# Residual scaling moved to VectorE, and work reordered at three handovers of a two-block graph attention kernel

## What was changed

The residual's scale and bias become one VectorE operation in PSUM for each half and tile; the four bias matmuls, the four ScalarE scalings and what prepared the bias rows are gone. The second half's weights are transposed one chunk sooner, and its aggregate starts one chunk sooner. In conv2 the matmuls of tile 0 are put in an order in which the 512-column piece ends ahead of two 256-column matmuls, and those of tile 1 take the low weights last. One of two matmuls on zeros after the transposes of x1's first tile is dropped. VectorE's statistics of a biased half are taken in a call of their own. At the end, the second tile's last sums stay in PSUM, and two output writes become one.

```diff
@@ GpSimd @@
-            pool.memset(bias_pick[:, :].bitcast(F32), 0.0).then_inc(pick_set, 1)
-            ...
-                pool.tensor_tensor(row, rows_hc[32:33, 3, half_at * HW:(half_at + 1) * HW], row.bitcast(F32),
-                                   ALU.subtract).then_inc(bias_row_done, 1)
@@ ScalarE @@
-            for half_at in range(2):
-                act.activation(bias_rows[half_at], rows_hc[0:BIAS_ROWS, 3, half_at * HW:(half_at + 1) * HW], ACT.Copy)\
-                   .then_inc(bias_row_hi, 1)
-                act.activation(of, of, ACT.Copy, scale=rstd0[:, i:i + 1]).then_inc(r_scaled, 1)
-            residual_scale(0, 0)
             chunks_hi(21, 24)
             weights_hi(A_GAT1B)
-            residual_scale(0, 1)
             chunks_hi(24, 27)
-            residual_scale(1, 0)
             h1_hi(0, 0)
-            residual_scale(1, 1)
             chunks_hi(27, 30)
@@ TensorE, aggregate_conv2 @@
-                    part(i, 1, pT_hi, h_hi, False, False)
-                    part(i, 1, pT_lo, h_hi, False, False)
-                    pe.wait_ge(h_lo0_done, before(A_CONV2) + NT + 1)
-                    part(i, 1, pT_hi, h_lo, False, True)
+                piece(0, 0, 1, pT_hi, h_hi)
+                piece(0, 0, 1, pT_lo, h_hi)
+                piece(1, 0, 1, pT_hi, h_hi)
+                pe.wait_ge(h_lo0_done, before(A_CONV2) + NT + 1)
+                piece(0, 0, 1, pT_hi, h_lo, final=True)
+                piece(1, 0, 1, pT_lo, h_hi)
+                piece(1, 0, 1, pT_hi, h_lo, final=True)
+                pe.wait_ge(wt_hi_done, NT)
+                both(1, 0, pT_hi, h_hi, first=True)
+                both(1, 0, pT_hi, h_lo)
+                both(1, 1, pT_hi, h_hi)
+                both(1, 1, pT_hi, h_lo)
+                pe.wait_ge(wt_lo_done, NT)
+                both(1, 0, pT_lo, h_hi)
+                both(1, 1, pT_lo, h_hi, final=True)
@@ TensorE, block 1 @@
-            keep_warm(2, PROJ)
+            keep_warm(1, PROJ)
-            def residual_bias(part, i):
-                pe.matmul(ps[:, to:to + HW], bias_pick[:, :], bias_rows[part],
-                          start=False, stop=True, skip_group_check=True).then_inc(r_done, 1)
                     if i == 1 and q["k"] == 0:
                         aggregate_half(A_GAT1A)
+                    if i == 1 and q["k"] == KD - 1:
+                        weights(A_GAT1B)
                     last = wide_product(q, 4 * BANK, i)
-            weights(A_GAT1B)
             for i in range(NT):
                 for q in wr1b:
-                    if i == 0 and q["k"] == 3:
+                    if i == 0 and q["k"] == 2:
                         aggregate_half(A_GAT1B)
-                    if i == 0 and q["k"] == 5:
-                        residual_bias(0, 0)
-                        residual_bias(0, 1)
                     if i == 1 and q["k"] == 2:
                         transpose_h1(0, 0)
-                    if i == 1 and q["k"] == 4:
-                        residual_bias(1, 0)
             ...
-                if q["k"] == 3:
-                    residual_bias(1, 1)
@@ VectorE @@
+            def residual(half_at, i):
+                if i == 0:
+                    dve.wait_ge(r_product, half_at + 1)
+                else:
+                    dve.wait_ge(chunk_used, plan[(3 + half_at) * KD - 1]["n"] + 1)
+                r = residual_at(half_at, i)
+                dve.scalar_tensor_tensor(r, r, rstd0[:, i:i + 1], rows_hc[:, 3, columns(half_at)], ALU.mult, ALU.add)\
+                   .then_inc(r_done, 1)
             biased_half(0, 0)
+            half_stats(0, 0)
             weigh(A_GAT1B, 0)
             weigh(A_GAT1B, 1)
             inverse_sums(A_GAT1B)
             biased_half(0, 1)
             weights_lo(A_GAT1B)
+            half_stats(0, 1)
+            residual(0, 0)
+            residual(0, 1)
             biased_half(1, 0)
+            half_stats(1, 0)
             ...
             h1_add(0, 1)
+            h1_scale(1, 1)
+            residual(1, 0)
+            h1_lo(0, 1)
             h1_add(1, 0)
-            h1_scale(1, 1)
-            h1_lo(0, 1)
+            residual(1, 1)
             h1_add(1, 1)
@@ VectorE, the end @@
-            dve.tensor_tensor(y[1][:, N:D], ps[:, R2_AT + D + N:R2_AT + 2 * D], y[1][:, N:D], ALU.add)\
-               .then_inc(r2_added, 1)
+            own_cols = ps[:, R2_AT + D + N:R2_AT + 2 * D]
+            dve.tensor_tensor(own_cols, own_cols, y[1][:, N:D], ALU.add).then_inc(r2_added, 1)
             ...
-            for cols, t in ((slice(N, D // 2), y[1][:, N:D // 2]), (slice(0, N), last_cols)):
-                dve.tensor_scalar(x_sb[:, 1, cols], t, mv[:, 1, 0:1], rstd[:, 1:2],
-                                  ALU.subtract, ALU.mult).then_inc(out_ready, 1)
+            dve.tensor_scalar(x_sb[:, 1, OUT_HALVES[0]], sums[:, OUT_HALVES[0]], mv[:, 1, 0:1], rstd[:, 1:2],
+                              ALU.subtract, ALU.mult).then_inc(out_ready, 1)
```

More of the change, by code:

```diff
@@ L186, in build_gnn @@
         half = sb("half", [P, 1])
-        bias_pick = sb("bias_pick", [P, P], F32R)
         hot_homes = [t.bitcast(BF16) for t in (am[:].rearrange("p a b c -> p (a b c)"),
@@ L335, in build_gnn @@
         eps_done = sem("eps_done")
-        pick_set = sem("pick_set")
-        bias_row_hi = sem("bias_row_hi")
-        bias_row_done = sem("bias_row_done")
         r_done = sem("r_done")
@@ L350, in build_gnn @@
         r_product = sem("r_product")
-        r_scaled = sem("r_scaled")
         tile0_done = sem("tile0_done")
@@ L526, in pair @@
             return slice(c, c + 1)
-        BIAS_ROWS = P
-        bias_rows = [t[0:BIAS_ROWS, 6:8, :].rearrange("p k n -> p (k n)") for t in (zT_hi, zT_lo)]
         def x1T_part(t, i, part):
@@ L557, in build_gnn @@
         ON_ACT = [(3, 0)]
-        R_ORDER = [(0, 0), (0, 1), (1, 0), (1, 1)]
         WT_AT = [2 * BANK, BANK + N]
@@ L651, in _ @@
             sp.dma_start(out[0:P, :], x_sb[:, 0, :]).then_inc(stored, 16)
-            sp.wait_ge(out_ready, 2)
+            sp.wait_ge(out_ready, 1)
             sp.dma_start(out[P:N, OUT_HALVES[0]], x_sb[:, 1, OUT_HALVES[0]]).then_inc(stored, 16)
@@ L714, in _ @@
             split_lo(pool, PHASES - 1, LATE[1])
-            pool.wait_ge(*lo_count(PHASES - 1, LATE[1]))
-            pool.wait_ge(bias_row_hi, 2)
-            for half_at in range(2):
-                row = bias_rows[half_at][32:33, :]
-                if half_at > 0:
-                    pool.wait_ge(bias_row_done, half_at)
-                pool.tensor_tensor(row, rows_hc[32:33, 3, half_at * HW:(half_at + 1) * HW], row.bitcast(F32),
-                                   ALU.subtract).then_inc(bias_row_done, 1)
-            pool.wait_ge(bias_row_done, 2)
             def inverse_root(n, i):
@@ L1470, in aggregate_conv2 @@
             def aggregate_conv2():
[L1472 to L1484, removed]
-                        pe.wait_ge(h_lo0_done, before(A_CONV2) + NT + 1)
[L1486 to L1492, removed]
-                    part(i, 1, pT_hi, h_hi, False, False)
-                    part(i, 1, pT_lo, h_hi, False, False)
-                    pe.wait_ge(h_lo0_done, before(A_CONV2) + NT + 1)
-                    part(i, 1, pT_hi, h_lo, False, True)
+                def piece(n, i, j, weights_part, features, first=False, final=False):
+                    lo, hi = NAT_PIECES[n]
+                    done = pe.matmul(ps[:, NAT_AT[i] + lo:NAT_AT[i] + hi], weights_part[:, 0, j, i * P:(i + 1) * P],
+                                     feat(features, A_CONV2, j)[:, lo:hi], start=first, stop=final)
+                    if final:
+                        done.then_inc(conv2_done, 1)
@@ new lines, in both @@
+                def both(*of, **more):
+                    for n in range(2):
+                        piece(n, *of, **more)
+                pe.wait_ge(wt_hi_done, 1)
+                pe.wait_ge(h_hi_part, 1)
+                pe.wait_ge(h_hi_done, before(A_CONV2) + 1)
+                both(0, 0, pT_hi, h_hi, first=True)
+                pe.wait_ge(h_lo0_done, before(A_CONV2) + 1)
+                both(0, 0, pT_hi, h_lo)
+                pe.wait_ge(wt_lo_done, 1)
+                both(0, 0, pT_lo, h_hi)
@@ new lines, in aggregate_conv2 @@
+                pe.wait_ge(h_hi_part, NT)
+                pe.wait_ge(h_hi_done, before(A_CONV2) + NT)
+                piece(0, 0, 1, pT_hi, h_hi)
[6 more added lines that the diff above has]
+                pe.wait_ge(wt_hi_done, NT)
@@ L2108, in biased_half, with half_stats @@
                                              ALU.mult, ALU.add).then_inc(biased, 1)
+            def half_stats(half_at, i):
                 dve.wait_ge(biased, HH * (BIASED.index((half_at, i)) + 1))
-                dve.bn_stats(group_stats(1, i, half_at), y1).then_inc(stats_done, 1)
+                dve.bn_stats(group_stats(1, i, half_at), y1_at(half_at, i)).then_inc(stats_done, 1)
             BIASED = [(0, 0), (0, 1), (1, 0), (1, 1)]
```

(25 more changed lines are left out.)

## What the kernel has to compute

```python
# block 0: 8 heads of 768 columns, ELU, then one head (conv2)
x = layernorm(x + gat(elu(gat(x, W1, 8 heads)), W2, 1 head))
# block 1: 4 heads of 256 columns, then one head of 768
h0 = x
h = gat(x, W1, heads=4)                 # 256 x 1024
h = relu(layer_norm(h, g1, be1))
h = h + (h0 @ Wr1 + br1)                # the first residual: scaled and biased
h1 = h
h = layer_norm(gat(h, W2, heads=1), g2, be2)
h = h + (h1 @ Wr2 + br2)                # the second residual
out = layernorm(x + h)                  # see below
```

## The kernel as it stood

| | |
|---|---|
| median of three runs | 354.04 us |
| the profiled execution's time | 353.47 us |
| its span | 351.7 us |
| TensorE matmuls busy | 344.7 us, 98% |
| VectorE busy | 211.9 us, 60% |
| ScalarE busy | 222.6 us, 63% |
| GpSimd busy | 252.6 us, 72% |
| chain that ended last, by engine | PE 93%, DVE 4%, DMA 1% |

### One profiled run, no edit

One profiled execution on the slowest core, in us unless ns is written; L12 is line 12 of the kernel. 1 busy time (PEld: TensorE's weight loads), 2 busy tenths in 40 slices (PEclk: granted clock), 3 DMA queues, 4 the chain that ended last, 5 costly groups with the idle time before them and its releaser, 6 DMA issues.

```text
span 351.7 us, 6076 instructions
## 1 busy us (share of the span) xinstructions
PE 344.7 (98%) x2054; PEld 297.9 (85%) x2056; DVE 211.9 (60%) x540; ACT 222.6 (63%) x389; POOL 252.6 (72%) x170
## 2 busy tenths in 40 slices
PE   8999999999999999999999999999999999999994
PEld 4888889889888988988898898899777888888883
DVE  4999883264536417344641824455797897944776
ACT  5997697547736854864765486478685776354601
POOL 2479669667693975869488396869958898697911
PEclk9999999999999999999999999999999999999998
DMA  7988958575647547665654668665463657256002
GB/s 241 315 302 244 406 193 265 174 241 141 234 132 227 179 127 231 154 204 174 184 183 166 200 168 265 192 174 176 138 211 117 218 182 194 100 153 204 2 0 89
DMA packets 24833, 65.95 MB, mean 188 GB/s; under 512 B 1984, under 2 KB 3056, under 8 KB 24816
## 3 DMA queue, kind: packets, MB, share of 16 engines
q1 hardware_dynamic: 20880, 55.55, 48.3%
q10 hardware_dynamic: 3936, 10.18, 11.0%
HBM read 64.94 MB, written 0.79 MB: 187 GB/s over the span
## 4 chain that ended last, share of the span: by engine, by line
PE 93%; DVE 4%; DMA 1%; issue 0%; ACT 0%; DVEq 0%
PE ps L1138 64%; PE ps L1240 10%; PE ps L1523 10%; PE ps L1587 2%; PE ps L1206 1%; DMA x_sb<-in_x 1%; PE ps L1333 1%; PE ps L1191 1%; DVE stats L1987 1%; PE ps L1475 1%; PE ps L1269 1%; DVE ps L2221 1%; PE ps L1608 1%; DVE z L2228 1%; PE ps L1291 0%
## 5 line engine op out<-in xcount | busy, mean ns | idle before, releaser
L406 POOL TENSOR_TENSOR ring_lo<-raw,ring_hi 128x768 fp32r<-128x768 f32 x92 | 167.4, 1857 | 63.9 <-ACT ring_hi L393 63.8
L393 ACT ACTIVATE ring_hi<-raw 128x768 fp32r<-128x768 f32 x96 | 77.5, 840 | 34.2 <-PE ps L1138 28.1
L1138 PE MATMUL ps<-ring_hi,zT_hi 128*128 128x256 f32 (+1 forms) x256 | 69.7, 345 | 0.0
L1138 PE MATMUL ps<-ring_lo,zT_hi 128*128 128x256 f32 (+1 forms) x256 | 67.8, 338 | 0.0
L1138 PE MATMUL ps<-ring_hi,zT_lo 128*128 128x512 f32 (+1 forms) x256 | 67.4, 338 | 0.0
L422 POOL TENSOR_TENSOR ring_lo<-raw,ring_hi 128x512 fp32r<-128x512 f32 (+1 forms) x40 | 59.4, 1520 | 9.1 <-ACT ring_hi L415 8.9
L1755 DVE CUSTOM_DVE_ANT_0 e<-ps,att 128x768 f32<-128x768 f32 x36 | 32.4, 954 | 47.0 <-PE ps L1138 47.0
L1138 PE MATMUL ps<-ring_hi,xT_hi 128*128 128x512 f32 (+1 forms) x192 | 51.2, 340 | 0.0
L1138 PE MATMUL ps<-ring_hi,xT_lo 128*128 128x512 f32 (+1 forms) x192 | 50.7, 337 | 0.0
L1138 PE MATMUL ps<-ring_lo,xT_hi 128*128 128x512 f32 (+1 forms) x192 | 50.5, 337 | 0.0
L1138 PEld LDWEIGHTS ps<-ring_lo,zT_hi 128*128 128x128 f32 x256 | 43.3, 188 | 5.5
(11 more groups left out here) (205 smaller groups left out, 558.6 us busy)
## 6 DMA issues: line engine op xcount, KB each, us to landing
raw<-in_L_gnn_W SPq DMA_DIRECT2D x54, 768.0 KB, 4.5
raw<-in_L_gnn_Wr SPq DMA_DIRECT2D x8, 768.0 KB, 4.4
att<-in_L_gnn_a_src ACTq DMA_DIRECT2D x10, 384.0 KB, 3.9
att<-in_L_gnn_a_dst ACTq DMA_DIRECT2D x10, 384.0 KB, 5.0
raw<-in_L_gnn_W SPq DMA_DIRECT2D x4, 384.0 KB, 5.2
x_sb<-in_x SPq DMA_DIRECT2D x2, 256.0 KB, 5.7
rows_hc<-in_L_gnn_b SPq DMA_DIRECT2D x1, 512.0 KB, 7.7
rows_hc<-in_L_gnn_g SPq DMA_DIRECT2D x1, 512.0 KB, 8.5
```

The lines of the kernel that those rows point to most:

```text
L393: eng.activation(slot_hi(c), raw_chunk(c), ACT.Copy).then_inc(hi_done, 1)
L406: eng.tensor_tensor(slot_lo(c), raw_chunk(c), slot_hi(c).bitcast(F32), ALU.subtract)\
L1138: last = pe.matmul(ps[:, at + to:at + to + hi - lo], a, b[:, lo:hi], start=start and n == 0 and to != D, stop=stop and n == PASSES - 1, sk ...
```

## Expected

The prediction took TensorE as the bound where the change acts, with VectorE, ScalarE and GpSimd working ahead. Its terms, 0.97 + 0.12 + 0.15 - 0.2 = 1.04 us less, gave 353.0 us, range 352.3 to 353.9.

## On the chip

New time over old: 0.9973, so close to no change.

The changed kernel takes 352.99 us, the median of eight runs (352.56 to 353.39), against 354.04 us for eight runs of the kernel before (353.57 to 354.42). The ratio is 0.9973, with a 95% interval of 0.9962 to 0.9983. That is 1.05 us less.

A forecast was written before the change was run, and what follows sets the result against it.

The forecast's parts named there:

- four matmuls fewer in TensorE's queue: Block 1's first residual: the four bias matmuls go, which the chain gives 0.47, 0.27 and 0.23 us, together 0.97 us less.
- The sooner aggregate: Second half's weights: their transposes move ahead of the residual's last chunk and wait for VectorE, a new stall of about 0.2 us.
- VectorE has room for the four scalings: Two scalings cost at most 1.76 us and fit VectorE's 2.06 us idle before 297.61 us; the others fall where it idles later.
- the strongest way to no gain: At h1's transposes: scalings and sooner aggregate make VectorE the later engine, TensorE waits twice, 0.9 us each: 354.8 us.
- Conv2's order: In conv2, tile 0's last wide matmul moves ahead of a narrow one, so VectorE's first sum starts about 0.12 us sooner.
- The dropped matmul on zeros: The second idle-filling matmul, which ran beside ScalarE's copy: dropping it is worth nothing.
- The end, two output writes made one: At the kernel's end, two writes spanning 348.20 to 349.00 become one, about 0.15 us less.

## Afterwards

### Why the prediction was right

Forecast were 353.0 us and a gain of 1.04 us; measured were 352.99 us and 1.05 us. The main term was right. Two small terms were wrong and one gain was missing, and that these cancelled to 0.01 us was luck.

**The main cause, four matmuls fewer in TensorE's queue: right.** The gain comes from the four bias matmuls of block 1's first residual, which had taken 0.97 us in TensorE's chain of waits and are gone. The forecast gave them just that, because TensorE was the bound. The chain between conv2's handover and the end of h1's transposes became 0.94 us shorter. With eight matmuls on zeros put into the changed kernel, it took 354.64 us, 1.6 us over the changed kernel, and they stood in the chain with 1.78 us, or 0.22 us each. The work taken from ScalarE (3.6 us of busy time) and from GpSimd (3.3 us) was not what paid: that run keeps all of this relief, and it is 0.64 us slower than the kernel before. The matmuls pay because wide ones follow each other at 0.23 to 0.24 us without idle time. The Trainium skill ("TensorE: Matmul & The Clock Gate", section "Back-to-back issue gap") gives N / 2.4 + 2.5 ns as the isolated gap of a matmul at the full clock, about 216 ns for 512 columns. The spacing here is some 8% above it, at a granted clock of 1.00 (2.4 GHz). The same section gives about 131 ns per 512-column matmul for a sustained stream of weight loads and matmuls. This trace does not agree: in such a stream, without idle time, it shows 0.23 to 0.24 us, and the measurement decides.

**The sooner aggregate, counted as a cost only: the step that was incomplete.** The forecast saw in it a new stall of about 0.2 us, at the transposes of the second half's weights. The stall was there with 0.11 us: the transposes took 0.98 us where they had taken 0.87. What the forecast left out is what the earlier place gives. The second half's aggregate starts VectorE's chain of bias, statistics, normalisation and addition, and that chain ends at the transposes of h1's tile 1. Before, VectorE already held TensorE up there (0.61 us for transposes that take 0.44). With three bias matmuls gone ahead of them (0.47 + 0.27 us), TensorE arrives 0.74 us sooner and would have waited longer. With the residual's move alone and the aggregate at its old place, the kernel took 353.46 us, 0.54 us under before. With everything changed but the place of the weights and the aggregate, it took 353.49 us, 0.51 us under before. In both of these runs the trace shows TensorE waiting for VectorE at the transposes of h1's tile 1, which take 0.66 us there and 0.44 us in the changed kernel. So the residual's move is worth half of the gain by itself. The aggregate one chunk sooner lets the other half come through, about 0.4 us in the traces and 0.5 us by the medians, whose intervals just overlap.

**VectorE has room for the four scalings: right, with almost nothing to spare.** The forecast bounded two scalings by 1.76 us, against 2.06 us that VectorE sat idle ahead of the second half. They took 1.40 us, and as the aggregate also came sooner, 0.12 us of idle time is left. The forecast named as the strongest way to no gain that TensorE would wait for VectorE twice at h1's transposes, 0.9 us each, because of these scalings and the sooner aggregate. No such wait is in the changed kernel. One came with the later aggregate, and it cost about 0.5 us.

**Conv2's order, forecast as 0.12 us: wrong.** The forecast took the place of one 256-column matmul as the gain and let it reach block 1. VectorE's first sum started 0.06 us sooner, as the wide piece's last matmul moved up by 0.11 us and ran 0.05 us longer. It was given back at once, for VectorE's second tile and TensorE's low-part products came 0.03 us later than before. The dropped matmul on zeros was forecast as worth nothing, and with it and the other two parts alone no gain showed; it was not tried by itself.

**The end, two output writes made one, forecast as 0.15 us: wrong.** VectorE's write in one piece took 0.12 us less than the two, but the span ended 3.5 us after its start as before: the two last stores landed 0.1 to 0.4 us later after their issue. With conv2's order, the dropped matmul and the new end alone the kernel took 354.28 us against 354.00 us, ratio 1.0006 (0.9997 to 1.0015).

So the two terms that failed, 0.27 us together, were made good by the stall that was 0.1 us smaller than forecast and the 0.17 us wait at h1's transposes that went: 0.97 - 0.11 + 0.17 = 1.03 us. Less the 0.03 us by which the low-part products came later, that is the 1.00 us of the two traces.

### What to carry to other kernels

Where TensorE runs without idle time, a matmul that does a vector engine's job (a bias by a picking matrix) costs its full place in the queue, and moving it pays as long as the other engine keeps its deadline. Taking work out of the bound engine brings it sooner to every handover, so look for the next place at which it will wait, and start that chain's first input sooner by as much. A handover that gets shorter is worth something only if the next thing its receiver needs also comes sooner: here 0.06 us won at conv2 were gone at the second tile.

### What the hardware showed that was not expected

With eight matmuls more, the following stretch of W2 and second-residual products ran 0.2 us faster (32.43 us from h1's last transposes to VectorE's output write, against 32.63 or 32.64 us in the other five profiles), at the same granted clock of 1.00 and without idle time in either. The cause is open.

ScalarE's last store of 192 KB landed 1.9 us after its issue where it was issued 0.15 us ahead of SyncE's store of VectorE's half (two profiles), and 2.3 us where it was 0.04 us ahead (four profiles). SyncE's landed after 2.2 to 2.3 us and 2.4 to 2.5 us. Whether the closeness is the reason was not tried.

One profiled execution can lie 0.6 us from its kernel's median, and here two of them hid the whole gain of 1.05 us. Stretches measured from a common row showed 1.00 us of it. They do not always agree so well: with conv2's order, the dropped matmul and the end alone they gave 0.02 us less than before, and the medians 0.28 us more, with an interval that holds no difference.
